# Softmax sums of the first attention spread by a block of ones, inverted at full width on VectorE

**Profile.** One profiled execution on the slowest core, in us unless ns is written; L12 is line 12 of the kernel. 1 busy time (PEld: TensorE's weight loads), 2 busy tenths in 40 slices (PEclk: granted clock), 3 DMA queues, 4 the chain that ended last, 5 costly groups with the idle time before them and its releaser, 6 DMA issues.

```text
span 383.5 us, 7096 instructions; the slowest of 8 cores (379.6 to 383.5 us)
## 1 busy us (share of the span) xinstructions
PE 333.4 (87%) x1824; PEld 203.6 (53%) x1824; DVE 238.8 (62%) x488; ACT 155.0 (40%) x296; POOL 136.2 (36%) x143
## 2 busy tenths in 40 slices
PE   0387799999999999999999999796999999999841
PEld 0276576666677575576445468354444454444321
DVE  7784866585437329965544364876786878976224
ACT  1234134133233443312443412554575665666720
POOL 7243339525228658692765782200000000100001
PEclk9999889989899999886999998995999999999985
DMA  6728767404200240340034100003400000100000
GB/s 182 215 40 207 165 146 174 97 18 94 57 2 3 62 105 0 69 101 2 1 85 100 37 3 3 2 18 94 96 17 3 1 3 1 29 2 3 0 0 27
DMA packets 15237, 21.69 MB, mean 57 GB/s; under 512 B 3232, under 2 KB 6752, under 8 KB 15200
## 3 DMA queue, kind: packets, MB, share of 16 engines
q1 hardware_dynamic: 15200, 21.25, 23.0%
HBM read 3.81 MB, written 0.52 MB: 11 GB/s over the span
## 4 chain that ended last, share of the span: by engine, by line
PE 71%; DVE 12%; issue 6%; DMA 4%; ACT 3%; SPq 3%; POOL 1%; DVEq 0%; POOLq 0%; ACTq 0%
PE attn L825 10%; PE ring L950 8%; PE attn L851 7%; PE ring L807 7%; PE ring L888 7%; PE ring L835 7%; PE ring L808 4%; PE ring L876 4%; DMA steps<-hilo 4%; PE ring L902 4%; PE ring L914 3%; DVE mx L1344 3%; PE ring L922 2%; ACT probs L1007 2%; PE ring L932 1%
## 5 line engine op out<-in xcount | busy, mean ns | idle before, releaser
L1007 ACT ACTIVATE probs<-ring 128x512 f32<-128x512 f32 (+1 forms) x208 | 112.3, 584 | 103.6 <-PE ring L810 37.1
L1344 DVE TENSOR_REDUCE mx<-ring 128x1 fp32r<-128x512 f32 x128 | 81.1, 683 | 24.7 <-PE ring L950 24.3
L1129 POOL TENSOR_TENSOR probs<-probs 128x256 f32<-128x256 f32 (+2 forms) x64 | 59.0, 925 | 21.9 <-ACT probs L1007 19.5
L1160 POOL TENSOR_TENSOR rstd<-var,neghalf 128x4 f32<-128x4 f32 (+1 forms) x8 | 9.3, 1169 | 145.5 <-DVE var L1229 145.5
L1293 DVE TENSOR_REDUCE mx<-ring 128x1 f32<-128x512 f32 x64 | 36.7, 585 | 25.2 <-PE ring L888 17.4
L825 PE MATMUL attn<-probs,v 128*64 128x512 f32 (+3 forms) x192 | 41.4, 524 | 0.9 <-ACT probs L1007 0.5
L851 PE MATMUL attn<-probs,v 128*32 128x512 f32 x256 | 34.2, 604 | 5.9 <-ACT probs L1007 4.9
L1142 POOL TENSOR_TENSOR rqk<-rtmp 128x256 f32<-128x256 f32 x32 | 24.6, 772 | 39.4 <-DVE rtmp L1271 36.7
L888 PE MATMUL ring<-k,steps 128*128 128x512 f32 (+2 forms) x64 | 29.0, 480 | 5.2 <-DMA steps<-hilo 5.2
L1271 DVE TENSOR_TENSOR rtmp<-ring,rope 128x512 f32<-128x512 f32 x32 | 22.0, 687 | 14.5 <-PE ring L876 13.4
L807 PE MATMUL ring<-steps,k 128*128 128x512 f32 (+2 forms) x64 | 28.1, 439 | 0.0
(11 more groups left out here) (131 smaller groups left out, 595.3 us busy)
## 6 DMA issues: line engine op xcount, KB each, us to landing
steps<-hilo SPq DMA_DIRECT2D x24, 256.0 KB, 3.7
steps<-hilo SPq DMA_DIRECT2D x24, 128.0 KB, 3.5
k<-hilo SPq DMA_DIRECT2D x8, 256.0 KB, 3.9
steps<-hilo SPq DMA_DIRECT2D x32, 64.0 KB, 2.0
rope<-rope_in_dram SPq DMA_DIRECT2D x2, 512.0 KB, 8.0
k<-hilo SPq DMA_DIRECT2D x8, 128.0 KB, 3.6
k<-hilo SPq DMA_DIRECT2D x16, 64.0 KB, 2.0
qs<-hilo SPq DMA_DIRECT2D x16, 64.0 KB, 2.0
```

The costliest lines, as they stand in the source:

```text
L1007: nc.scalar.activation(probs[:, SLOT_OF[u], c0:c1], bank_of(item)[:, c0:c1], ACT.Exp, scale=SCALE1 if item[0] == "unit1" else SCALE2).then ...
L1129: add(a[:, q0:], a[:, q0:], probs[:, SLOT_OF[u], c0:c0 + HALF - q0], ALU.add).then_inc(sum_done, 1)
L1344: last = V.tensor_reduce(mx2[:, a, b, HT * h + qb:HT * h + qb + 1], m[:, :], AX_X, ALU.max)
```

**Old kernel.**

| | before |
|---|---|
| time, median of 3 runs (lowest, highest) | 387.63 us (385.57, 388.16) |
| profiled execution: its own time, and its span | 385.03 us, 383.5 us |
| PE busy | 333.4 us, 87% |
| PEld busy | 203.6 us, 53% |
| DVE busy | 238.8 us, 62% |
| ACT busy | 155.0 us, 40% |
| POOL busy | 136.2 us, 36% |
| chain that ended last, by engine | PE 71%, DVE 12%, issue 6%, DMA 4%, ACT 3%, SPq 3% |
| mean granted clock of the cores | 0.931 to 0.949 |

**Task.**

```python
# L0_attn_x [8, 1024, 128], all float32
x = x + layernorm(attn(layernorm(x), Wq, Wk, Wv, Wo))
x = x + layernorm(ffn(layernorm(x), ...))

def attn(x):                                  # 8 heads of 64, T = 1024
    q, k, v = heads(x @ Wq.T), heads(x @ Wk.T), heads(x @ Wv.T)
    q, k = apply_rope(q), apply_rope(k)
    scores = where(causal, q @ k.T / 8, -inf)
    probs = softmax(scores)
    return merge(probs @ v) @ Wo.T

def ffn(x):                                   # a second attention: 8 heads of 16, not causal
    # four experts by position, expert e projects only the first 128 >> e features
    q, k, v = per_expert_projections(layernorm(x) * norm_w + norm_b)
    return per_expert_output(softmax(q @ k.T * 128 ** -0.5) @ v) + x
```

**Modification.**

`sum1` multiplies a 128x64 block of ones by `acc`, once for each head of the pair, so that the sums of 512 queries stand on 64 rows for each head. VectorE takes the reciprocal of all 128x512 of them straight into `ot`. `turn1` and `repeat`, their two ScalarE copies and their buffers are gone; `ones` is wider. The scheduler gets new times and a few other dependencies, and the entries of `PULL` for `turn1` and `repeat` go.

```diff
...
 def divide(n):
-    return [("sum1", n), ("turn1", n), ("repeat", n), ("scale", n)]
+    return [("sum1", n), ("scale", n)]
 
...
     "y0T": "PAV", "wsplit": "AV", "V": "PA", "rot": "PVG", "split": "AV", "stack": "S", "max1": "PV", "unit2": "PA",
-    "pv1": "P", "pv2": "P", "sum1": "PV", "turn1": "PA", "repeat": "PA", "scale": "V", "stats": "VG", "norm": "V",
+    "pv1": "P", "pv2": "P", "sum1": "PV", "scale": "V", "stats": "VG", "norm": "V",
     "oproj": "PA", "x1": "V", "xnT": "PA", "proj2": "PAVS", "v2p": "PV", "max2": "PV", "top2": "PAS", "oev": "A",
...
     "split": (0.55, 0.88), "stack": (1.8,), "max1": (0.25, 0.58), "unit2": (0.22, 0.64), "pv1": (0.72,),
-    "pv2": (1.42,), "sum1": (0.87, 0.22), "turn1": (0.35, 0.25), "repeat": (0.94, 1.02), "scale": (0.96,),
+    "pv2": (1.42,), "sum1": (1.2, 4.3), "scale": (0.7,),
     "stats": (1.9, 1.0), "norm": (2.13,), "oproj": (15.22, 0.45), "x1": (0.43,), "xnT": (0.56, 0.82),
...
             out["G"].append((("sum1", item[1] - 2), "P"))
+        if k == "unit1" and item[2] >= 2:
+            out["G"].append((("unit1", item[1], item[2] - 1, item[3]), "G"))
     if k in ("pv1", "pv2"):
...
             out["P"].append((("v2p", item[2]), "V"))
-    if k in ("sum1", "turn1", "repeat", "scale"):
+    if k in ("sum1", "scale"):
         n = item[1]
         if k == "sum1":
-            out["P"].append((UNITS[first_unit(n + 1) - 1], "G"))
-            if n >= 2:
-                out["V"].append((("turn1", n - 2), "P"))
-        else:
-            out[first] += [last(i) for i in {"turn1": [("sum1", n)], "repeat": [("turn1", n)],
-                                             "scale": [("repeat", n)]}[k]]
-        if k == "turn1" and n >= 2:
-            out["A"].append((("repeat", n - 2), "P"))
-        if k == "repeat":
-            out["A"].append((("oproj", 0), "P") if half_of(n) else (WSPLITS[PAIRS - 1], "V"))
+            out["P"] += [(UNITS[first_unit(n + 1) - i], "G") for i in (1, 2)]
+            out["V"].append((("oproj", 0), "P") if half_of(n) else (WSPLITS[PAIRS - 1], "V"))
         if k == "scale":
-            out["V"].append((("pv1", n, len(GROUPS1[half_of(n)]) - 1), "P"))
+            out["V"] += [(("sum1", n), "V"), (("pv1", n, len(GROUPS1[half_of(n)]) - 1), "P")]
     if k == "oev":
...
 
-ACT_FREES = ("V", "top1", "turn1", "repeat", "oproj", "xnT", "proj2", "top2", "aoT")
+ACT_FREES = ("V", "top1", "oproj", "xnT", "proj2", "top2", "aoT")
 DVE_FREES = ("y0T", "sum1", "rot", "max1", "v2p", "max2", "o2T", "fproj")
...
-    "pv2 101": -9.5, "pv2 111": -10.0, "repeat 0": 2.5, "repeat 1": -1.0, "repeat 2": 0.6, "repeat 4": -9.9,
-    "repeat 7": 3.8, "resid 0": 4.7, "resid 1": -10.2, "rot 0": 1.1, "scale 0": -3.5, "scale 3": -0.9,
+    "pv2 101": -9.5, "pv2 111": -10.0, "resid 0": 4.7, "resid 1": -10.2, "rot 0": 1.1, "scale 0": -3.5, "scale 3": -0.9,
-    "sum1 6": -11.6, "sum1 7": -36.5, "top1 4": 7.0, "top2 010": -3.0, "turn1 0": -0.7, "turn1 3": 0.6,
-    "turn1 4": -14.1, "turn1 5": 14.8, "turn1 6": 1.0, "turn1 7": -12.2, "unit1 7": 3.9, "unit2 001": 0.3,
+    "sum1 6": -11.6, "sum1 7": -36.5, "top1 4": 7.0, "top2 010": -3.0, "unit1 7": 3.9, "unit2 001": 0.3,
...
         parts = sb("parts", [P, 2])
-        ones = sb("ones", [P, 32])
+        ones = sb("ones", [P, D1])
         zero = sb("zero", [P, 1])
...
         acc = probs[:, NP:].rearrange("p (s h) t -> p s h t", h=2)
-        rsum = sb("rsum", [P, 2, 2 * HT])
-        rrow = sb("rrow", [2 * HT, 2, P])
         mx1 = sb("mx1", [P, 2, 2, 2 * HT])
...
                     sp.wait_ge(cleared, after("cleared", item))
-                    sp.dma_start(ks[c][row:row + 1].bitcast(F32), ones[:]).then_inc(ones_placed[c], 16)
+                    sp.dma_start(ks[c][row:row + 1].bitcast(F32), ones[:, 0:32]).then_inc(ones_placed[c], 16)
                 if k == "top2":
...
                     n = item[1]
-                    pe.wait_ge(sum_done, after("sum_done", UNITS1[first_unit(n + 1) - 1]))
+                    pe.wait_ge(sum_done, max(after("sum_done", UNITS1[first_unit(n + 1) - i]) for i in (1, 2)))
 
                     for h in range(2):
-                        for t in range(HT):
-                            last = mm(m[:, HT * h + t:HT * h + t + 1], acc[:, n % 2, h, t * P:(t + 1) * P], ones[:, 0:1],
-                                      start=True, stop=True)
-                if k == "turn1":
-                    n = item[1]
-                    pe.wait_ge(vec_done, after("vec_done", ("sum1", n)))
-                    last = mm(m[0:2 * HT, 0:P], rsum[:, n % 2, :], ident[:], start=True, stop=True)
-                if k == "repeat":
-                    n = item[1]
-                    pe.wait_ge(evac_done, after("evac_done", ("turn1", n)))
-                    for h in range(2):
-                        for t in range(HT):
-                            row = HT * h + t
-                            last = mm(m[D1 * h:D1 * h + D1, t * P:(t + 1) * P],
-                                      ident[0:2 * HT, row:row + 1].to_broadcast([2 * HT, D1]), rrow[:, n % 2, :],
-                                      start=True, stop=True, skip_group_check=True)
+                        last = mm(m[D1 * h:D1 * h + D1, :], ones[:], acc[:, n % 2, h, :], start=True, stop=True,
+                                  skip_group_check=True)
                 if k == "oproj":
...
                 act.wait_ge(m_ready, after("m_ready", item))
-                if k == "turn1":
-                    n = item[1]
-                    if n >= 2:
-                        act.wait_ge(m_ready, after("m_ready", ("repeat", n - 2)))
-                    nc.scalar.copy(rrow[:, n % 2, :], m[0:2 * HT, 0:P]).then_inc(evac_done, 1)
-                    return
                 if k == "top1":
...
                     dst = v1[:, item[1], :]
-                if k == "repeat":
-
-                    if half_of(item[1]):
-                        act.wait_ge(m_ready, after("m_ready", ("oproj", 0)))
-                    if item[1] == 0:
-                        act.wait_ge(vec_done, after("vec_done", WSPLITS[PAIRS - 1]))
-                    dst = ot[:, pair_of(item[1]), :]
                 if k == "oproj":
...
                     n = item[1]
-                    if n >= 2:
-                        dve.wait_ge(m_ready, after("m_ready", ("turn1", n - 2)))
-                    last = V.reciprocal(rsum[:, n % 2, :], m[:, 0:2 * HT])
+                    if half_of(n):
+
+                        dve.wait_ge(m_ready, after("m_ready", ("oproj", 0)))
+                    if n == 0:
+                        dve.wait_ge(vec_done, after("vec_done", WSPLITS[PAIRS - 1]))
+                    last = V.reciprocal(ot[:, pair_of(n), :], m[:, :])
                 if k == "scale":
                     n = item[1]
-                    dve.wait_ge(evac_done, after("evac_done", ("repeat", n)))
+                    dve.wait_ge(vec_done, after("vec_done", ("sum1", n)))
                     dve.wait_ge(pv_done, after("pv_done", ("pv1", n, len(GROUPS1[half_of(n)]) - 1)))
                     o = ot[:, pair_of(n), :]
                     last = V.tensor_tensor(o, O[n % 2][:, :], o, ALU.mult)

...
```

**After the run.** Run time went up by 2.0%.

| | before | changed |
|---|---|---|
| time, median of the runs | 387.89 us (385.57 to 388.25) | 399.44 us (394.84 to 411.31) |
| ratio to before, 95% interval | | 1.0195 [1.0146, 1.0244] |
| profiled execution: its own time, and its span | 385.03, 383.5 us | 394.84, 393.3 us |
| spans of the cores | 379.6 to 383.5 | 387.7 to 393.3 |
| mean granted clock of the cores | 0.931 to 0.949 | 0.916 to 0.936 |

In some runs, here two of the four changed ones (403.85 and 411.31 us), the cores of a die show a lower granted clock and take some per cent longer, and every ratio leaves such runs out. What is left, 394.84 and 395.03 us, is 2.0% above before, about 7.6 us.

What follows compares the result with a forecast made beforehand. The prediction took TensorE to bound most of the first attention. Of 20 us of TensorE time saved it let half count against 28 us more on VectorE: 10 us, from 387.6 to 378 us, 369 to 390 in eight of ten cases.

Steps and rivals of the forecast that it cites:

- TensorE sets the pace of the first attention, so time taken out there counts.: First attention, 60 to 220 us: TensorE busy practically throughout, VectorE little more than half, so removed TensorE time should shorten the run.
- 3.50 us go from each step and 1.01 come, 20 us in eight.: TensorE, each of eight steps: row sums 1.68, turn 0.32, spreading 1.50 go; two products come; net 2.5 us a step.
- The inversion takes 3 to 4.3 us.: VectorE's reciprocal of 512 columns, estimated near 6 ns a column; about 3.5 us more a step, 28 us in eight.
- Half of the 20 us is kept.: Whole run: 20 us of TensorE time saved counts for half, 10 us, from 387.6 to 378 us.
- 70 us free: VectorE from 60 to 220 us: some 70 us free, but only 12 from 140 to 180, where two or three inversions fall.
- The new order moves other waits, by an amount that no row shows.: Every engine: the program derives the order of work anew, so other waits move as well; no size given.
- The strongest way to the other side: VectorE limits, the new order loses a few us more, near 392 us.: Where maxima are reduced, each reciprocal stalls TensorE about as long as the removed products took; slower by over 1%: 0.17.

**Why the prediction was wrong.**

The forecast was 378 us, 10 us faster; the change is 2.0% slower, about 7.6 us, ratio 1.0195 [1.0146, 1.0244].

**The main cause is the new order of the engines' work.** The program derives it anew from the operations and their times. With all of the changed operations, the 3.36 us inversions among them, but every engine in the order of before, and the PSUM banks given out as before, the kernel took 384.62 us, ratio 0.9928 [0.9903, 0.9953]. The step from there to 1.0195 is the order: 2.7%, about 10 us. The rest of the change brings a little, because the inversion takes back most of what the products saved give.

The account, in ratios to the kernel before: products of sums, turn and spreading replaced, with a short copy in the inversion's place (the output is then multiplied by the sums, not divided) and the old order, 0.9555 (17 us gained, with an interval of 0.9458 to 0.9651, so 4 us either way); the inversion in that order brings it to 0.9928 (14 us given back); the new order to 1.0195 (10 us more).

The two costs are not independent. Taken the other way round, the new order costs 22 us with the copy (394.46 against 371.92 us), and the inversion on top of it nothing clear of the noise. Either one alone spoils most of the gain; what turns a small gain into a loss is the order.

Point by point:

- *TensorE sets the pace of the first attention, so time taken out there counts.* Right: with the two costs taken away, the kernel took 371.92 us.
- *3.50 us go from each step and 1.01 come, 20 us in eight.* Right. The new pair of products took 1.01 us at full clock, and 17 us showed in the time. TensorE's busy time multiplied by its mean granted clock, an estimate of what it would be at full clock, fell by 20 us (333.4 times 0.931 before, 304.9 times 0.951 with the old order and the copy).
- *The inversion takes 3 to 4.3 us.* Right: 3.36, or 6.3 ns for each further column ((3358 - 207) / (512 - 8)), against 692 ns in all for a copy of the same 512. The Trainium skill, "VectorE: DVE Perf Modes", section "First, the fixed hardware budget", has the reciprocal done by an iterated divide with a repeat count of 8. The trace agrees so far that it is slow for each column; no run here shows the repeats.
- *Half of the 20 us is kept.* This is the first step that failed. VectorE was to have 70 us free and to lose only some stalls; with the old order, 14 of the 17 us were given back and 3 kept. Of the 21 us that the inversions take beyond a copy, two thirds came back as time. From 60 us to the end of the first attention TensorE's idle time rose from 10.4 to 19.8 us; 5.8 of the 19.8 are waits for an inversion itself. Its busy time for the same products rose from 145.7 to 151.2 us as well, with the granted clock at 0.94 instead of 0.97, a part that the prediction did not reckon with. That VectorE has time free on average says little, since its list is in a fixed order, and a maximum, a rotation or a split that comes due behind an inversion waits up to 3.4 us for it.
- *The new order moves other waits, by an amount that no row shows.* Named, but entered with nothing in the likeliest case. It is the term that turned the sign: it measured 10 us. In the new order, putting a 0.69 us copy where the inversion stood left the kernel at 394.46 us, against 394.84 and 395.03 with the inversion: there the inversion isn't even what holds it.
- *The strongest way to the other side: VectorE limits, the new order loses a few us more, near 392 us.* That is the direction that came, with other sizes. The inversions gave back 14 of the 17 us and not all of them, and the new order lost 10 us and not a few, which together makes 395 us.

What in the order costs is shown only in outline. From 60 us to the end of the first attention TensorE is idle for 19.8 us with either order, but the new one takes 182.0 us for that part and the old one 171.0. That is the slowest core; the middle of the eight takes 177.6 against 169.6 us, with TensorE busy for 158.0 against 149.5.

Two things fill the difference. About 6 us is work of the second attention pulled ahead: on the slowest core 20 of 24 more matmuls, 12 of them score products of 128x512 that take 0.43 us each, and 8 products with the values. It doesn't shorten the second part, 151.3 against 151.9 us. The rest, 2 us on the middle core and about 5 on the slowest, is products of the same kind and count that take longer. The granted clock of that part is 0.91 to 0.95 over the eight cores, against 0.93 to 0.95 in the old order, and it is the slowest core, with 0.91, that is timed. Both are read from windows and were not tested each by itself.

Moving the two norms that held up the splits of steps 6 and 7 brought the first of these splits 3.1 us forward, counted from the end of the first half, but the end of the first attention not at all, and left the kernel at 393.97 us. Planning with 0.7 us for the inversion gave a third order with the same time, 394.1 us, which loses 9 us in the second attention: TensorE is busy for 10 us more there with nearly the same count of matmuls, at a granted clock of 0.86 instead of 0.92. Joined at the end of the first half, old and then new gave 1.0092, new and then old 1.0173. So the loss isn't in one place.

What the change gave up is one order that fitted the operations of before (only 1.4 us of TensorE idle from 60 us to the end of the first attention). Why the scheduler makes a worse order of the new operations stays open: its pulls, its times and its dependencies all changed, and only the time told for the inversion was varied. Whether another order would bring the changed operations below 384 us was not tried.

**What to carry to other kernels.**

Where a program lays out its engines by a scheduler, a change of operations is two changes; run the new operations in the old order, with the dropped entries cut out, before judging them. Price a long operation on an engine with "free" time by what queues behind it in its fixed list, not by its share of busy time: here 21 us of added VectorE time cost 14 us in the old order, with VectorE at 62% before. And when taking out one suspect leaves the time unchanged, take it out in the other order too: the copy in place of the inversion gained nothing clear of the noise in the new order and 3.7% in the old.

**What the runs showed of the hardware.**

VectorE's reciprocal took 207 ns for 8 columns, 254 for 16 and 3358 for 512, while copy, product and maximum over 512 columns took about 0.69 us each.

The granted clock of TensorE moved with the order. In the profiled executions the cores had means of 0.930 to 0.940 with the changed operations in the old order and 0.916 to 0.936 in the new; with the copy it was 0.950 to 0.960 against 0.910 to 0.927. In the changed kernel low stretches come right after TensorE stood still (window, length, busy us, granted clock before the last two figures):

```profile
145.00:150.00 5.00, 2.43 (x13) 0.91 (x10) 2.21 (x7) 0.60 (x1) 3.82 (x5) 0.94 0.68 165
150.00:155.00 5.00, 3.46 (x11) 2.43 (x11) 4.20 (x3) 1.12 (x2) 0.00 (x0) 0.50 0.26 75
...
175.00:180.00 5.00, 2.48 (x13) 1.56 (x12) 0.70 (x2) 0.69 (x1) 5.00 (x2) 1.00 0.73 183
180.00:185.00 5.00, 4.65 (x10) 1.89 (x11) 4.39 (x6) 0.00 (x0) 1.32 (x1) 0.51 0.12 30
185.00:190.00 5.00, 5.00 (x12) 2.09 (x11) 4.64 (x7) 1.48 (x3) 0.00 (x0) 0.50 0.30 76
```

0.50 is the 1.2 GHz level of the two. The Trainium skill, "TensorE: Matmul & The Clock Gate", section "HAM oscillation — how this bites in real kernels", describes this pattern, waits for DMAs that let the clock fall, so that what follows runs at half rate. The trace agrees at these two places. Not every fall follows a wait: in the kernel before the clock was 0.50 from 170 to 180 us, with TensorE shown busy throughout.

```profile
165.00:170.00 5.00, 5.00 (x38) 3.58 (x36) 2.95 (x6) 0.59 (x1) 4.86 (x4) 0.99 0.61 142
170.00:175.00 5.00, 5.00 (x24) 3.50 (x23) 2.18 (x6) 0.58 (x3) 4.26 (x2) 0.50 0.03 4
175.00:180.00 5.00, 5.00 (x15) 3.27 (x16) 3.95 (x9) 1.16 (x3) 0.00 (x0) 0.50 0.00 0
```
